# A two-way token recurrence by pairs of sequences, in tiles of the TensorE array

## What was changed

The eight sequences are taken as four pairs. The input's ten rows are laid out four times, at partitions 0, 32, 64 and 96, one for each half of each sequence of a pair; a pair's four input matmuls use those four tiles of 32 rows and 128 columns. The state matmul of 128 by 128 becomes two of 64 by 64, one for each direction. The even sequence of a pair uses the quadrants on the diagonal. The odd one uses the other two, which swaps its directions' places in each round, so that its input weights come in two versions. TensorE does the states of a pair, then the inputs of the next pair, and the loop over rounds is unrolled on TensorE. ScalarE's and VectorE's programs are the same.

```diff
-        w1b = sbuf(ctx, "w1b", [10, 128])
-        w2b = sbuf(ctx, "w2b", [128, 128])
+        w1b = sbuf(ctx, "w1b", [128, 2, 128])
+        w2d = sbuf(ctx, "w2d", [128, D])
...
-            x10 = sbuf(inner, "x10", [10, B, L])
+            x10 = sbuf(inner, "x10", [128, B // 2, HALF])
...
-                    def into(b, h):
-                        return ps[b % 4][:, h, 0:HALF]
-
-                    for b in range(B):
-                        if b >= 4:
-                            pe.wait_ge((kept_act, kept_vec)[b % 2], (b - 4) // 2 + 1)
-                        for h in range(2):
-                            mm = pe.matmul(into(b, h), w1b[:, :], x10[:, b, h * HALF:(h + 1) * HALF],
-                                           start=True, stop=True)
-                        mm.then_inc(summed, 1)
-                    with pe.Fori(1, ROUNDS) as t:
-                        for b0 in range(0, B, 4):
-                            for b in range(b0, b0 + 4):
-                                pe.wait_ge((kept_act, kept_vec)[b % 2], t * 4 + (b // 2 - 1))
-                                for h in range(2):
-                                    pe.matmul(into(b, h), w1b[:, :], x10[:, b, h * HALF:(h + 1) * HALF],
-                                              start=True, stop=False)
-                            for b in range(b0, b0 + 4):
-                                pe.wait_ge((kept_act, kept_vec)[b % 2], t * 4 - 3 + b // 2)
-                                for h in range(2):
-                                    mm = pe.matmul(into(b, h), w2b[:, :], state[:, b, h * HALF:(h + 1) * HALF],
+                    def into(b, h, lo=0, hi=128):
+                        return ps[b % 4][lo:hi, h, 0:HALF]
+
+                    def from_input(t, p):
+                        if t or p >= 2:
+                            pe.wait_ge(kept_act, t * 4 + p - 1)
+                            pe.wait_ge(kept_vec, t * 4 + p - 1)
+                        for b in (2 * p, 2 * p + 1):
+                            for h in range(2):
+                                lo = 32 * (2 * (b % 2) + h)
+                                mm = pe.matmul(into(b, h), w1b[lo:lo + 10, (t + 1) % 2 * (b % 2), :],
+                                               x10[lo:lo + 10, p, :], start=True, stop=(t == 0))
+                            if t == 0:
+                                mm.then_inc(summed, 1)
+
+                    def from_state(t, p):
+                        pe.wait_ge(kept_act, t * 4 - 3 + p)
+                        pe.wait_ge(kept_vec, t * 4 - 3 + p)
+                        for turn in range(2):
+                            for b in (2 * p, 2 * p + 1):
+                                for lo in (0, 64):
+                                    h = turn ^ (lo // 64)
+                                    to = lo if b % 2 == 0 else 64 - lo
+                                    mm = pe.matmul(into(b, h, to, to + 64), w2d[lo:lo + 64, :],
+                                                   state[lo:lo + 64, b, h * HALF:(h + 1) * HALF],
                                                    start=False, stop=True)
-                                mm.then_inc(summed, 1)
+                                if turn == 1:
+                                    mm.then_inc(summed, 1)
+
+                    for p in range(B // 2):
+                        from_input(0, p)
+                    from_input(1, 0)
+                    for t in range(1, ROUNDS):
+                        for p in range(B // 2):
+                            from_state(t, p)
+                            if p < B // 2 - 1:
+                                from_input(t, p + 1)
+                            elif t < ROUNDS - 1:
+                                from_input(t + 1, 0)
```

More of the change, by code:

```diff
@@ L129, in _ @@
                 def _(sp):
-                    sp.dma_start(x10[:, :, :], A["x10"].rearrange("k (b l) -> k b l", b=B)).then_inc(loaded, 16)
-                    sp.dma_start(w1b[:, :], A["w1b"]).then_inc(loaded, 16)
-                    sp.dma_start(w2b[:, :], A["w2b"]).then_inc(loaded, 16)
+                    sp.dma_start(x10[:, :, :], A["x10"].rearrange("k (b l) -> k b l", b=B // 2)).then_inc(loaded, 16)
+                    sp.dma_start(w1b[:, :, :], A["w1b"].rearrange("k (s m) -> k s m", s=2)).then_inc(loaded, 16)
+                    sp.dma_start(w2d[:, :], A["w2d"]).then_inc(loaded, 16)
                     sp.dma_start(w4d[:, :], A["w4d"]).then_inc(loaded, 16)
@@ L1149, in arrange @@
     ones = np.ones((3, TOK), f)
-    z4, z64 = np.zeros((DIMS, D), f), np.zeros((D, D), f)
+    z4 = np.zeros((DIMS, D), f)
     w1, w2, w3, w4 = (g[f"L0_tok_W{k}"].T for k in (1, 2, 3, 4))
     b1, b2, b3, b4 = (g[f"L0_tok_b{k}"][None, :] for k in (1, 2, 3, 4))
+    straight = np.concatenate([np.concatenate([w1, z4], 1), np.concatenate([z4, w1], 1),
+                               np.concatenate([b1, b1], 1), np.concatenate([b2, b2], 1)])
+    both = np.concatenate([xf, xr, ones[0:2]])
+    x10, w1b = np.zeros((128, B // 2, HALF), f), np.zeros((128, 2, 128), f)
+    for k in range(4):
+        w1b[32 * k:32 * k + 10, 0] = straight
+        w1b[32 * k:32 * k + 10, 1] = np.roll(straight, D, axis=1)
+        for p in range(B // 2):
+            x10[32 * k:32 * k + 10, p] = both[:, p * 2 * L + k * HALF:p * 2 * L + (k + 1) * HALF]
     w, bias, wk = g["L0_attn_wqv_w"], g["L0_attn_wqv_b"], g["L0_attn_wk"]
@@ L1162, in arrange @@
     return {
[L1163 to L1166, removed]
+        "x10": x10.reshape(128, B // 2 * HALF), "x7": np.concatenate([xf, ones]),
+        "w1b": w1b.reshape(128, 256), "w2d": np.concatenate([w2, w2]),
         "w4d": np.concatenate([w4, w4]), "w3b": np.concatenate([w3, b3, b4, b4]),
```

## The computation

```python
def _L0_tok_ref(x, W1, b1, W2, b2, W3, b3, W4, b4):
    a = jnp.einsum('bdl,od->blo', x, W1) + b1          # x: (8, 4, 750), W1: (64, 4)
    up = jnp.zeros_like(a)
    down = jnp.zeros_like(a)
    for _ in range(8):
        up = jax.nn.relu(a + shift_r(up) @ W2.T + b2)   # W2: (64, 64)
        down = jax.nn.relu(a + shift_l(down) @ W2.T + b2)
    c = jnp.einsum('bdl,od->blo', x, W3) + b3
    return jax.nn.relu(c + (shift_r(up) @ W4.T + b4) + (shift_l(down) @ W4.T + b4))
...
h = _L0_tok_ref(x, ...)
h = h + _L0_attn_ref(_layernorm(h, axis=-1), ...)
h = h + _L0_ffn_ref(_layernorm(h, axis=-1), ...)
```

## Where the time went without the edit

| What | Value |
|---|---|
| Median time | 9251.48 us |
| Profiled execution, own time | 9246.59 us |
| Its span | 9244.7 us |
| Mean granted TensorE clock | 0.975 |
| TensorE (PE) busy | 9044.4 us, 98% |
| ScalarE (ACT) busy | 7702.4 us, 83% |
| VectorE (DVE) busy | 7115.9 us, 77% |
| Input matmuls of the recurrence, L161 and L169 | 20.4 and 98.2 us |
| State matmuls of the recurrence, L174 | 104.1 us |

### One profiled run, no edit

How to read it: one execution, slowest core, us unless ns; L and a number is a source line. 1 busy time by engine, 2 the same in 40 slices (tenths; PEclk the granted TensorE clock), 3 DMA queues, 4 the chain that set the end, 5 groups by cost and what they waited for, 6 DMA issues and landing times. The chain is left out here.

```text
span 9244.7 us, 256257 instructions
## 1 busy us (share of the span) xinstructions
PE 9044.4 (98%) x115274; PEld 7335.2 (79%) x115274; DVE 7115.9 (77%) x5443; ACT 7702.4 (83%) x3699; POOL 97.0 (1%) x90
## 2 busy tenths in 40 slices
PE   9779999999999999999999999999999999999979
PEld 5338887799978998698857988888957987688867
DVE  1578888888888888888888888888888888888843
ACT  1149999999999999999999999999999999999933
POOL 0000000000000000000000000000000000000021
PEclk7789999999999999999999999999999999999988
DMA  0231010000001010101001010100010010100000
GB/s 3 87 102 16 2 16 2 16 2 16 2 2 16 2 16 2 16 2 16 2 2 16 2 16 2 16 2 16 2 16 2 2 16 2 16 2 2 2 12 4
DMA packets 135197, 113.27 MB, mean 12 GB/s; under 512 B 111238, under 2 KB 115152, under 8 KB 133949
## 3 DMA queue, kind: packets, MB, share of 16 engines
q1 hardware_dynamic: 134118, 96.87, 5.4%
HBM read 56.61 MB, written 40.22 MB: 10 GB/s over the span
## 5 line engine op out<-in xcount | busy, mean ns | idle before, releaser
L660 PE MATMUL sc<-ring,window 128*32 128x375 f32 x96000 | 7965.6, 478 | 1.7 <-DVE ring L781 1.7
L711 ACT ACTIVATE ring<-qx,xs 128x3000 f32<-128x3000 f32 x2624 | 7178.2, 2792 | 726.1 <-PE sc L660 725.2
L781 DVE TENSOR_SCALAR ring<-qx,xs 128x3000 f32<-128x3000 f32 x3376 | 6131.3, 1837 | 1480.2 <-PE sc L660 1404.0
L660 PEld LDWEIGHTS sc<-ring,window 128*32 128x32 f32 x96000 | 6156.1, 109 | 1275.7 <-issue 449.9
L633 PEld LDWEIGHTS acc<-ext,vf 128*32 128x32 f32 x9408 | 364.0, 109 | 37.5 <-issue 11.9
L620 PE MATMUL acc<-ex,vb 128*32 128x375 f32 x3088 | 383.4, 478 | 1.5 <-DVE ex L738 1.5
L633 PE MATMUL acc<-ext,vf 128*32 128x128 f32 (+1 forms) x9408 | 375.0, 270 | 0.2 <-DVE ext L746 0.2
L746 DVE STREAM_TRANSPOSE ext<-ex 128x768 f32<-128x768 f32 x385 | 374.1, 972 | 0.6
L696 ACT ACTIVATE ex<-sc 128x750 f32<-128x750 f32 x385 | 299.0, 777 | 5.6 <-PE sc L660 5.6
L1072 ACT ACTIVATE hid<-pu,b1c 128x500 f32<-128x500 f32 x192 | 122.5, 677 | 212.1 <-PE pu L1036 212.1
L649 PE MATMUL sc<-ksum,select 128*32 128x375 bf16 x3072 | 261.6, 324 | 35.7 <-DMA vf<-scratch_v 19.8
(11 more groups left out here) (169 smaller groups left out, 1421.0 us busy)
## 6 DMA issues: line engine op xcount, KB each, us to landing
qx<-scratch_qk SPq DMA_DIRECT2D x64, 375.0 KB
scratch_v<-vs SPq DMA_DIRECT2D x38, 480.0 KB, 4.2
scratch_qk<-qs SPq DMA_DIRECT2D x32, 375.0 KB, 2.7
vb<-scratch_v SPq DMA_DIRECT2D x128, 92.0 KB
vf<-scratch_v SPq DMA_DIRECT2D x64, 184.0 KB
scratch_v<-w SPq DMA_DIRECT2D x12, 480.0 KB, 4.2
xs<-scratch_x SPq DMA_DIRECT2D x16, 187.5 KB
vb<-scratch_v SPq DMA_DIRECT2D x128, 1.8 KB
```

The costliest lines, as they stand in the source:

```text
L660: mm = pe.matmul(bank[32 * j:32 * j + 32, h, 0:HALF], window[:, HALF_NH * g + j, ROWS - 1 - i:3 * ROWS - 1 - i], ring[:, slot, j, h * HALF ...
L711: act.activation(flat(ring[:, (HALF * g + k) % RING, :, :]), flat(qx[g][:, :, :]), ACT.Abs, bias=xs[g][:, 1, k:k + 1], scale=0.5).then_inc ...
L781: vec.tensor_scalar(flat(ring[:, (HALF * g + k) % RING, :, :]), flat(qx[g][:, :, :]), xs[g][:, 0, k:k + 1], xs[g][:, 1, k:k + 1], ALU.max, ...
```

## Measured

The edit saved 1.6% of the run time.

The kernel takes 9102.09 us (9077.65 to 9107.82) where the kernel before took 9248.74 us in the same comparison: a ratio of 0.984, with a 95% interval of 0.9823 to 0.9857, so some 147 us less.

The account below looks back on a forecast made before the run. TensorE was taken to bound the recurrence, some 222 us; 58 us of records plus some 10 us at full clock would save about 150 us. Leaning to nearly full clock, about 135 us saved gave 9118 us, range 9088 to 9178 us.

Parts of the forecast that it names:

- Tiles overlap fully: Recurrence matmuls: four row tiles or quadrants run side by side, 0.083 us a record, a quarter of 0.32 us.
- The other side that it named: Recurrence: tiles don't overlap, 704 records at 0.32 us, 225 us at full clock, about 9330 us; chance of slower 0.03.
- The sum: Recurrence on TensorE: 704 records at 0.083 us make 58 us at full clock, plus some 10 us for shape changes and weights.
- The clock: TensorE in the recurrence: nearly full clock leaned to, about 135 us saved; about 150 us at full, 83 us at half.
- The load: Before the recurrence: the larger input load, on 128 partitions, may delay the start by 3 us.
- Evacuation and the path: Recurrence: VectorE's 0.94 us a pair, parallel with ScalarE, isn't the new bound; all of the stage lies on the path.

## Review

### Why the prediction came true, and which steps of it missed

**The main cause of the measured outcome.** The recurrence, which stands on the path by itself, went from 222.6 to 76.1 us, and two things did that, each with a large part of it: a granted clock that rose from 0.74 to 1.00, and matmuls side by side in tiles. With only the input matmuls widened from ten rows to 120 (the same ten laid out twelve times), the same instructions in the same order, the clock was 1.00 and the recurrence took 156.2 us: 66.5 us for the clock alone. From there to the change's 76.1 us are 80.1 us for the tiles at full clock. The two aren't independent. With the states in quadrants and the inputs left on ten rows the clock fell to 0.57 (1.2 GHz for much of the time) and the kernel was no faster (9246.13 against 9248.21 us); with the same inputs on 120 rows the clock was 1.00 and that kernel took 9171.97 us. With the inputs in row tiles alone the clock was 1.00, the recurrence took 111.2 us and the kernel 9144.86 us. So the input tiles are the part on which the rest hangs: they shorten the inputs and give back the clock.

**Tiles overlap fully.** The prediction put four tiles at a quarter of a record's time each, borne out ahead only by attention's column tiles. This was right for row tiles and quadrants too. At the full clock a group of four state records follows the last after 0.31 us, as a single record does without tiles (0.316 us), and in the first sixteen input records, also at the full clock, the second, third and fourth groups of four begin 0.32 us apart. The other side that it named, that tiles don't overlap, with 9330 us, didn't happen.

**The sum.** It said 58 us of records and some 10 us for changes of tile shape and less well hidden weights. Measured, inputs take 0.84 us where eight quarters of 0.316 us are 0.63 us, and states 1.42 us where sixteen quarters are 1.26 us, so 0.37 us a step and 10.4 us over 28 steps. That was well sized, and it comes with the change of shape: with the same order and no tiles the step has no such gap. The last four records of either kind begin 0.42 us before the next kind (39.62 and 40.04 us; 40.46 and 40.88 us), 0.11 us more than within a kind. The Trainium skill (TensorEngine Tiling (Array Packing), Key Properties) says that changing the tiling mode, and not only the tile, drains TensorE. The trace agrees, with 0.16 to 0.21 us for each change. A part of that is weights: those of a kind's first four records begin to load only with its matmuls (40.04 and 40.88 us), while without tiles they begin 0.31 us ahead (61.51 us for matmuls at 61.82 us), and the first four then take 0.42 us (inputs) and 0.37 us (states) in place of 0.31 us.

**The clock.** The prediction leaned to nearly full clock from the 40 rows of the inputs and their smaller share of the time, but kept some 15 us back for doubt, and so forecast 135 us saved. In the rounds from 25 us on the clock was fully 1.00, and 147 us went. What the start cost was not in the sum: the first 15.8 us, granted 0.57 and with waits for the first relus, do what takes some 9 us at the full clock (seven groups of inputs and two of states). Between 40.3 and 212 us of the kernel before, TensorE was busy for all of 171.70 us and was granted 0.74; on 120 rows in place of ten, with nothing else changed in its instructions, it was busy for all of 135.78 us and was granted 1.00. The Trainium skill (TensorE: Matmul & The Clock Gate, Part 1) lets the gate follow how busy the engine has been. The busy time of the trace doesn't tell these two apart; what differs is the rows of the input matmuls. In the kernel before, each of the 13 falls of the clock in the rounds lies in a group of ten-row inputs and each of the 14 rises in a group of states. With the states in quadrants and ten-row inputs the link is less plain: all nine falls lie in groups of states, which were shorter there. Whether the input tiles keep the clock by their 40 rows, by their 0.84 us of a step, or both, no run separates. Nor does one separate the rows from the larger sums that an input added twelve times over makes; but with the inputs in row tiles the sums were the old ones, and the clock was 1.00 too.

**The load.** This step failed: a start up to 3 us later for an input of 750 KB on 128 partitions in place of 234.4 KB on ten. The recurrence began 0.8 us earlier, at 9.21 in place of 10.03 us. Two more runs repeat it: with the same 750 KB and only the inputs in tiles it began at 9.16 us, with 234.4 KB and only the states in quadrants at 10.10 us. In the trace of the change the transfers reached 436 GB/s in one microsecond, in that of before no more than 225.

**Evacuation and the path.** That VectorE and ScalarE wouldn't become the bound was right: a step is 2.26 us, and in each ScalarE waits 1.47 us and VectorE 1.32 us for TensorE. That all of the stage lies on the path was right: 146.6 us less in the recurrence and 0.8 us at its start stand against 147 us in the time.

The forecast of 9118 us was 16 us above the measured 9102.09 us, inside its range of 9088 to 9178 us. Three steps were off. The doubt about the clock (some 15 us) and the load (3 us later forecast, 0.8 us earlier measured) lay on the cautious side; the slow start, some 7 us that the sum left out, lay on the other. The last two partly cancel, so it is in part luck that the sum's saving at the full clock, about 150 us, comes so close to the measured 147 us.

### What to carry to other kernels

The ten-row matmuls of this kernel had two prices: their own columns, and the clock that everything around them ran at (0.74 with them, 1.00 on 120 rows). Read the granted clock of the stage before counting records, and ask first which matmuls use few rows; making the others faster alone can return nothing, as the states in quadrants did (a ratio of 0.9993). Row tiles mended both here, for about 0.2 us at each change of tile shape. Longer series of one shape should make fewer changes, which no run tested. One place is left: the mix behind the recurrence alternates matmuls on 128 rows and on seven, was granted 0.51 from 85.2 to 134 us of the kernel after, and takes some 57 us; whether more rows would lift its clock was not tried.

### What the runs showed of the hardware that was not expected

TensorE was granted less than its full clock while it was busy without a gap. The same stage, with the same number of records of 375 columns, ran at 0.74 with ten-row inputs and at 1.00 with 120-row inputs. The clock fell further, to 0.57, when the state matmuls between the ten-row inputs became shorter. And with an input load of three times the bytes over 128 partitions the recurrence began sooner (9.21 us) than with the small one over ten (10.03 us); the cause was not looked for.
